# Per-tile instruction orders on every engine, weight products in the gaps, and no dummy matmuls

### What is the reference?

```python
def reference(x, ctx, ...):                                  # x (32, 64, 256), ctx (32, 64, 64)
    x = x + L0_attn(layernorm(x))     # 16 heads, ternary weights, 8-bit activations, softmax
    x = x + L0_xattn(layernorm(x))    # 32 query heads on 8 key/value heads of the context
    x = x + L0_ffn(layernorm(x))      # 64 experts (top 8) and a shared one, all computed here
    x = x + L1_attn(layernorm(x))     # causal, 16 heads
    x = x + L1_xattn(layernorm(x))    # 16 heads, latent keys: chains of weight matrices
    x = x + L1_ffn(layernorm(x))      # 256 -> 768 -> 256, weights rounded to float8_e4m3
    return x
# L1_xattn: scores = x Wq.T w_kc_q W_qr (rope(ctx) W_kr).T per head; out = attn rope(ctx) w_kc_kv.T Wo.T
# float8 rounding of a weight in the kernel: exponent, step, add, subtract, test, guard (VectorE)
```

### What was edited?

- Every loop over tiles is replaced by a written list of per-tile, per-half calls, another one for each engine; softmax signals are kept per tile.
- No dummy matmul is called (252 matmul records before). The fold has four pieces ("a" and "n" apart) with results in places of their own, called between the attention pieces.
- The input is loaded first; constants and context are loaded by ScalarE's queue; the fourth ternary matrix is loaded after some of the fold's weights.
- In the cross and the causal attention the exponential is taken from PSUM after the transpose, in the place of a copy; the cross attention's two halves of heads are normalized together.
- Query/key and value are quantized apart; the quantization has fewer small operations.
- During the expert loop VectorE does 10 rounding pieces (exponent, step of 5 chunks) in pairs 28 to 32, not 12 in pairs 19 to 30. The rest stand in the causal and latent attention.
- The last layer works in 12 units of 128 tokens with four buffers, tile 0 first; layernorms are per tile.

```diff
-WARM = dict(xT=8, qkv=2, qkT=(24, 4), probs=(12, 12, 2, 2), y=4, yT=(8, 8), out=2, cross=3, qT=3, xy=5, xprobs=5, xout=10, route=4, gu=5)
-WARM1 = dict(xT=24, qkv=2, scores=2, probs=4, y=3, yT=7, out=3, q_xT=20, q=3, lprobs=(2, 2, 0, 0), m_xT=20, ffn=5)
 # PE, first attention
-            fold_to(FOLD["qkv"])
-            for u in TILE:
-                keep_warm(WARM["qkT"][u], 7)
-                pe.wait_ge(S.a_qkv, u + 1)
+            attention_qk(0)
+            attention_qk(1)
+            fold_g_piece(1)
+            attention_v(0)
+            attention_v(1)
+            fold_t_piece(0)
+            fold_a_piece(0)
+            qkT(0, 0)
+            fold_t_piece(1)
+            qkT(1, 0)
...
 # ACT
+            def exp_T(u, h, ps_done, n, done):
                 act.wait_ge(ps_done, n)
+                act.activation(half(PT_flat[u], h), half(psW[u], h), ACT.Exp).then_inc(done, 1)
...
 # DVE, expert loop
                 if p + AHEAD < PAIRS:
                     split_lo(p + AHEAD)
-                if p > FFN_PAIR:
-                    round_to(min(p - FFN_PAIR, 2 * FCHUNKS))
+                elif p - (PAIRS - AHEAD) < FCHUNKS:
+                    exponent(p - (PAIRS - AHEAD))
+                    step(p - (PAIRS - AHEAD))
...
 # DVE, causal attention
-            round_to(ROUND["xT"])
+            causal_in(0)
+            exponent(5)
+            causal_in(1)
+            step(5)
+            add(0)
+            subtract(0)
+            guard(0)
+            causal_v(0)
+            add(1)
+            subtract(1)
+            guard(1)
+            causal_v(1)
+            add(2)
+            causal_less_max(0, 0)
...
 # PE, end
-            for m in range(3):
-                ffn_in(m)
-            for m in range(FC):
-                if m + 3 < FC:
-                    ffn_in(m + 3)
-                ffn_out(m)
+            latent_context(1, 1)
+            moe_xT(0, 1)
+            latent_out(1, 1)
+            ffn_in(0)
+            ffn_in(1)
+            ffn_in(2)
+            ffn_in(3)
+            ffn_in(4)
+            moe_xT(1, 1)
+            ffn_in(5)
+            ffn_out(0)
```

More of the change, by code:

```diff
@@ L46 @@
 FFN_PAIR = 18
[L48 to L59, removed]
-WARM = dict(xT=8, qkv=2, qkT=(24, 4), probs=(12, 12, 2, 2), y=4, yT=(8, 8), out=2, cross=3, qT=3, xy=5, xprobs=5, xout=10, route=4, gu=5)
-WARM1 = dict(xT=24, qkv=2, scores=2, probs=4, y=3, yT=7, out=3, q_xT=20, q=3, lprobs=(2, 2, 0, 0), m_xT=20, ffn=5)
+FOLD_HALF = HEADS // 4
+PICKS_AFTER = (5, 8)
 FFN_LOAD = {FFN_PAIR + 2 * c: c for c in range(FCHUNKS)}
@@ L129, in half, with hcount, count @@
     return ap[:, n * h:n * h + n]
-def count(layer, u, h):
-    return 2 * (TILES * layer + u) + h + 1
-HALVES = [(u, h) for u in TILE for h in range(2)]
+def hcount(k, h):
+    return 2 * k + h + 1
+def count(u, h):
+    return 2 * u + h + 1
 def build(nc, x_in, ctx_in, consts, maskb, picks, l0w, router, experts, wproj, wout, wqrT, wkrT, wkcqT, wq,
@@ L147, in sems @@
             return [ctx.enter_context(nc.semaphore(f"{name}{k}")) for k in range(n)]
-        S = Signals(*(ctx.enter_context(nc.semaphore(name)) for name in SIGNALS))
+        S = Signals(*(sems(name, TILES) if name in BY_TILE else ctx.enter_context(nc.semaphore(name)) for name in SIGNALS))
         l0_loaded = sems("l0_loaded", 4)
-        prep_loaded = [dict(zip(PREP_LOADS, sems(f"prep_loaded_half{h}_", len(PREP_LOADS)))) for h in range(2)]
+        prep_loaded = [dict(zip("gtan", sems(f"prep_loaded_half{h}_", 4))) for h in range(2)]
         stage_loaded = sems("stage_loaded", STAGES)
         ffn_loaded = sems("ffn_loaded", FCHUNKS)
-        own_sems = dict(zip(("kernel", "attention", "cross", "causal", "latent", "round"), sems("dve_own", 6)))
+        own_sems = dict(zip(("attention", "causal", "round"), sems("dve_own", 3)))
         PS = ctx.enter_context(nc.psum_tensor("PS", [P, 8, 512], F32))
@@ L320, in chunks @@
                 return [ap[:, k * P:(k + 1) * P] for k in range(n)]
[L322 to L364, removed]
@@ new lines, in fold_t_piece @@
+            def fold_t_piece(m):
+                pe.wait_ge(prep_loaded[m // FOLD_HALF]["t"], 16)
+                pe.wait_ge(S.p_g, m + 1)
+                if m:
+                    pe.wait_ge(S.p_a, m)
+                for j in range(2):
+                    for c in range(2):
+                        last = pe.matmul(ps_ft[:, 64 * j:64 * j + 64], staged["wkcqT"][:, 2 * m + j, P * c:P * c + P],
+                                         fold_g[:, (2 * j + c) * 64:(2 * j + c) * 64 + 64], start=(c == 0), stop=(c == 1))
+                last.then_inc(S.p_t_ps, 1)
@@ L390, in _, with weight_sums @@
[L390 to L396, removed]
-            keep_warm(WARM["xT"], 7)
-            for u in TILE:
+            def weight_sums(lo, hi, before):
+                pe.wait_ge(S.pool_init, 1)
+                pe.wait_ge(S.mags, hi)
+                if before:
+                    pe.wait_ge(S.thresholds, before)
+                pe.matmul(PS[:, 7, lo:hi], ones[:], wmag[:, lo:hi], start=True, stop=True).then_inc(S.sums_ps, 1)
@@ L452, in yT, with probs_T, attention_probs_T, causal_probs_T @@
-            def yT(u, n):
-                pe.wait_ge(S.a_yn, n)
+                    last.then_inc(S.a_s_ps[u], 1)
+            def probs_T(u, h, ready, n, out_signal):
+                pe.wait_ge(ready, n)
+                transposes(half(psW[u], h), chunks(half(E[u], h), 4)).then_inc(out_signal, 1)
+            def attention_probs_T(u, h):
+                probs_T(u, h, S.a_w[u], hcount(0, h), S.a_pt_ps[u])
+            def causal_probs_T(u, h):
+                probs_T(u, h, S.a_sub[u], hcount(1, h), S.a_pt_ps[u])
@@ new lines, in attend @@
+            def attend(u, layer, v, width, h):
+                if h == 0:
+                    pe.wait_ge(S.a_vbd, layer * TILES + u + 1)
+                    pe.wait_ge(S.thresholds, 3)
+                pe.wait_ge(S.a_pt[u], hcount(layer, h))
+                for m in range(4 * h, 4 * h + 4):
+                    for b in range(2):
+                        last = pe.matmul(ps_y[u][64 * b:64 * b + 64, 2 * width * m:2 * width * (m + 1)], PT[u][:, m, 64 * b:64 * b + 64],
+                                         v[u][:, b, m].rearrange("p j d -> p (j d)"), start=True, stop=True)
+                if h:
+                    last.then_inc(S.a_y_ps, 1)
@@ L525, in _ @@
[L525 to L538 removed]
+                if c:
+                    pe.wait_ge(S.x_pt[u], hcount(0, h))
@@ new lines, in _ @@
+            attention_qk(1)
[7 more added lines that the diff above has]
+            qkT(1, 0)
+            fold_a_piece(1)
+            weight_sums(3, 4, 2)
+            scores(0, 0)
+            fold_n_piece(0)
+            scores(1, 0)
+            fold_g_piece(2)
+            fold_t_piece(2)
+            fold_n_piece(1)
+            fold_a_piece(2)
@@ new lines, in _ @@
+            fold_t_piece(4)
+            fold_g_piece(5)
+            fold_a_piece(4)
+            yT(1, 0)
+            query_T(0, 0)
+            fold_n_piece(4)
+            project_out(1, 0, ternp)
+            fold_g_piece(6)
+            fold_t_piece(5)
+            cross_scores(0, 0, 0)
+            cross_scores(0, 0, 1)
+            fold_n_piece(5)
+            fold_a_piece(5)
+            fold_g_piece(7)
+            cross_probs_T(0, 0, 0)
+            query_T(1, 0)
+            fold_t_piece(6)
@@ new lines, in _ @@
+            pe.wait_ge(S.l1_loaded, 16 * 4)
+            causal_xT(0)
+            causal_xT(1)
+            causal_qk(0)
+            causal_v(0)
+            qkT(0, 1)
+            causal_qk(1)
+            causal_v(1)
+            qkT(1, 1)
+            scores(0, 1, mbias)
+            causal_probs_T(0, 0)
+            scores(1, 1, mbias)
+            causal_probs_T(0, 1)
+            causal_attend(0, 0)
+            causal_attend(0, 1)
+            causal_probs_T(1, 0)
+            causal_probs_T(1, 1)
@@ new lines, in _ @@
+            ffn_in(4)
+            moe_xT(1, 1)
+            ffn_in(5)
+            ffn_out(0)
+            ffn_out(1)
+            ffn_in(6)
+            ffn_out(2)
+            ffn_in(7)
+            ffn_out(3)
+            ffn_in(8)
+            ffn_in(9)
+            ffn_in(10)
+            ffn_in(11)
+            ffn_out(4)
+            ffn_out(5)
+            ffn_out(6)
+            ffn_out(7)
+            ffn_out(8)
+            ffn_out(9)
+            ffn_out(10)
+            ffn_out(11)
@@ L859, in _ @@
-            fold_to(FOLD["qkT"])
-            for u, h in HALVES:
-                exp(u, h, S.a_sub, count(0, u, h), S.a_exp)
-                if (u, h) == (0, 1):
-                    fold_to(FOLD["scores"])
-            for u, h in HALVES:
-                pt_copy(u, h, S.a_pt_ps, count(0, u, h), S.a_pt, bias=-MAGIC)
-                if (u, h) == (0, 1):
-                    fold_to(FOLD["probs"])
-            splits = [0]
-            def split_to(n):
-                while splits[0] < n:
```

(265 more changed lines are left out.)

1294 lines of the change are left out of this document (602 added, 692 removed).

### What does the profiler show before the change?

The page is one execution under the profiler, slowest core; times in us unless marked ns, Lnnn a source line. Parts: engine busy times, 40 slices in busy tenths (PEclk is TensorE's granted clock), DMA queues, the critical chain, the costliest instruction groups (busy, mean ns, idle before and its releaser), DMA issues.

```text
span 252.1 us, 4969 instructions; the slowest of 8 cores (240.7 to 252.1 us)
## 1 busy us (share of the span) xinstructions
PE 219.4 (87%) x1896; PEld 175.4 (70%) x1896; DVE 169.6 (67%) x390; ACT 126.9 (50%) x299; POOL 59.9 (24%) x80
## 2 busy tenths in 40 slices
PE   0166799798987999999999999889899899999993
PEld 0154677687844887689888888667755688978781
DVE  1987203957668557158788889998589987581364
ACT  2732109627337325457888785743328712454251
POOL 2700507100100010626344443323213001140100
PEclk9999659999997798589999999999999999999999
DMA  5999999102100250627588985000000000000001
GB/s 154 181 245 315 196 359 313 44 3 75 53 0 3 68 226 1 220 71 214 150 288 287 319 270 187 9 0 0 3 0 3 0 3 1 3 0 0 0 3 42
DMA packets 9431, 27.14 MB, mean 108 GB/s; under 512 B 1216, under 2 KB 2048, under 8 KB 8704
## 3 DMA queue, kind: packets, MB, share of 16 engines
q1 hardware_dynamic: 9120, 25.78, 34.0%
q10 hardware_dynamic: 288, 1.05, 1.3%
HBM read 26.56 MB, written 0.26 MB: 106 GB/s over the span
## 4 chain that ended last, share of the span: by engine, by line
PE 53%; DVE 23%; issue 7%; DMA 7%; SPq 3%; ACT 3%; POOL 2%; POOLq 0%; DVEq 0%; ACTq 0%
PE PS L560 12%; DMA wreg<-woT_dram 7%; PE PS L381 6%; PE PS L586 6%; PE PS L360 4%; PE PS L316 4%; PE PS L349 3%; DVE E L1148 3%; PE PS L664 3%; DVE st L1146 3%; PE PS L363 2%; PE PS L728 2%; DVE wreg L1157 2%; SPq L290 2%; PE PS L505 2%
## 5 line engine op out<-in xcount | busy, mean ns | idle before, releaser
L560 PE MATMUL PS<-xT_hi,wreg 128*128 128x256 f16 x264 | 49.6, 276 | 0.0
L381 PE MATMUL PS<-ones,ident_b 128*128 128x256 bf16 x252 | 38.8, 297 | 0.0
L1089 POOL TENSOR_TENSOR hid<-hid 128x256 f16<-128x256 f32 x33 | 27.7, 839 | 45.7 <-ACT hid L752 45.7
L560 PE MATMUL PS<-xT_lo,wreg 128*128 128x256 f16 x132 | 36.5, 276 | 0.0
L1157 DVE SCALAR_TENSOR_TENSOR wreg<-stage,wreg 128x768 f16<-128x768 f32 x33 | 31.2, 952 | 1.0 <-ACT wreg L752 1.0
L586 PE MATMUL PS<-wreg,hid 128*128 128x256 f16 x198 | 28.2, 273 | 2.4 <-POOL hid L1089 1.6
L381 PEld LDWEIGHTS PS<-ones,ident_b 128*128 128x128 bf16 x252 | 25.4, 106 | 6.4 <-issue 1.3
L560 PEld LDWEIGHTS PS<-xT_hi,wreg 128*128 128x128 f16 x264 | 26.3, 99 | 3.4
L1146 DVE TENSOR_REDUCE st<-PS 128x8 f32<-128x512 f32 x20 | 13.7, 684 | 20.9 <-PE PS L428 14.7
L752 ACT ACTIVATE wreg<-stage 128x768 f16<-128x768 f32 x33 | 27.3, 836 | 0.1
L316 PE MATMUL PS<-cst,E 128*128 128x128 f32 x84 | 14.0, 301 | 12.6 <-ACT E L752 7.5
(11 more groups left out here) (202 smaller groups left out, 397.8 us busy)
## 6 DMA issues: line engine op xcount, KB each, us to landing
stage<-experts_dram SPq DMA_DIRECT2D x33, 384.0 KB, 4.5
wreg<-ffn_w_dram SPq DMA_DIRECT2D x6, 384.0 KB, 5.3
wreg<-wq_dram SPq DMA_DIRECT2D x2, 1024.0 KB, 19.4
wreg<-woT_dram SPq DMA_DIRECT2D x2, 1024.0 KB, 21.7
wreg<-wkcqT_dram SPq DMA_DIRECT2D x2, 768.0 KB, 17.8
wreg<-l0w_dram SPq DMA_DIRECT2D x4, 256.0 KB, 5.2
kq<-picks_dram ACTq DMA_DIRECT2D x2, 512.0 KB, 4.5
wreg<-wqrT_dram SPq DMA_DIRECT2D x2, 384.0 KB, 14.3
```

Of the source, the lines that this page charges most:

```text
L381: pe.matmul(PS[:, bank, 0:256], ident_b[:], ones[:].bitcast(BF16), start=True, stop=True)
L560: last = pe.matmul(ps_gu[s][:, TOK * h:TOK * h + TOK], w16[:, w + off:w + off + P], xT[:, c], start=(k == 0), stop=(k == 5))
L1089: pool.tensor_tensor(b_lo[p % 2], b_h[p % 2], b_hi[p % 2], ALU.subtract).then_inc(S.h_lo, 1)
```

### What were the times without the change?

| | |
|---|---|
| time, median of 3 runs | 251.97 us (251.74 to 252.53) |
| profiled execution, slowest core (5) | span 252.1 us |
| granted TensorE clock of that core, mean | 0.946 |
| engine busy: PE, DVE, ACT, POOL | 219.4, 169.6, 126.9, 59.9 us |
| chain that ended last: PE, DVE, DMA | 53%, 23%, 7% |
| of it the dummy matmuls (PE L381) | 6% |

### What was expected?

Bound in turn by TensorE's full, poorly ordered list, by TensorE then VectorE in the expert loop, and by layer 1's chain of short steps. 252 - 8 - 5 - 4 - 6 + 7 = 236, said 237 us; 226 to 250, 8 times in 10.

### What happened to the run time?

The kernel now needs 4.8% less time.

The kernel after took 241.01 us (median of 6 runs, 238.0 to 260.33), the kernel before, run beside it, 252.25 us. The ratio is 0.952 with a 95% interval of 0.941 to 0.963: faster by about 12 us. In some executions the cores of one die show a lower granted clock and end later (in the one of 260.33 us core 0 has 0.825 on the mean); the ratios are those of the other executions, so a median can differ from them a little.

The account below looks back on a forecast made before the run.

Parts of the forecast that it names:

- The way to a slower kernel that it named: Layer 1 and cross attention: without dummies the clock stays low, doubling 30 to 40 us of matmul time; some 256 us, slower 0.12.
- The front of the first attention: First attention: transposes wait behind fold pieces and 24 dummies; two short fold pieces stand there instead, 8 us less.
- The rest up to the experts: After the first attention's front: overlapped tiles, one ScalarE step fewer per cross softmax, fold pieces in waits; 5 us less.
- The clock: Causal and early latent attention: without dummies TensorE's real work is near half the time; low clock costs about 7 us.
- The stretch that it took as its model: 20 to 30 us before: real work near half the time, granted clock began to fall, to 0.76 in the next 15 us.
- The expert loop: Expert loop: rounding pieces on VectorE make a pair 2.60 us, not 2.07; over about 8 pairs 4 us go away.
- The feed-forward in 12 units: Layer 1's end: feed-forward starts on tile 0 while tile 1 is normalized; part of some 6 us less.
- the 6 us of layer 1: Layer 1: per-tile order, exponential in the copy's place and feed-forward starting on tile 0 give some 6 us.
- the front of the causal attention stays: Layer 1: ten rounding pieces stand ahead of the causal scores as before, so that front stays; no gain counted.

### Why was the prediction right, and where its terms were not?

The prediction of 237 us in 226 to 250 us held (241.01 us), and so did the direction. The sum was right to 4 us partly by luck: the 7 us that it set aside for a low clock behind the experts did not come, and some 8 us came for one ahead of them, on which it had not reckoned. The way to a slower kernel that it named, a clock that stays low without dummies (256 us), is real in the old order: there it gave 268.5 us.

**The main cause of the outcome** is that the new orders need no dummies: they fill TensorE's waits with real work, ahead of the experts and behind them, and so keep most of the clock. With the dummies alone taken from the kernel before, in the old orders, the time was 268.5 us (ratio 1.060, so some 15 us slower than before); with the new orders and no dummies either it is 241 us (0.952), some 27 us less. So the whole gain is from the rest of the change, and none from the removal. By the medians of the eight cores in the two profiles 12.7 us of the difference come from ahead of the experts, 2.4 from the experts and 11.5 from behind them. That the fold's pieces in TensorE's waits carry much of it is borne out by one run: with the last six of the eight fold steps of the new kernel run as one block ahead of the experts, all else as after, it took 286.4 us, 45 us more. The attention part was no shorter without them (57 us against 55 on a core with few low stretches), and the block ran at half clock for 46 us. But the kernel before has its pieces between the steps of the attention too, so what their new places add to the old is not shown, and neither is what the per-tile lists, the exponential in the place of a copy and the smaller quantization are worth apart. These were not run by themselves and stay open.

**The front of the first attention, forecast 8 us.** The first scores came 7.1 us earlier on the slowest cores (40.4 to 33.3 us), so the reading of dummies and fold pieces ahead of a ready operand was right: GpSimd had it ready at 28.8 us before and at 28.9 after. The step from there to the end was taken for granted: in the kernel before, with fold pieces and dummies moved from ahead of the first scores, these started some 5 us earlier, the first expert matmul came no earlier (median 100.8 us, before 99.9), and the end 3.4 us earlier with an interval that includes none (ratio 0.968 to 1.004). Starting the transposes alone earlier showed no gain (255.1 us beside 252.2, and 250.0 beside 250.2 for the fastest execution of each). The work that stood in front has to go somewhere.

**The rest up to the experts, forecast 5 us.** Measured 2.3 us on the slowest core (66.3 to 64.0 us). On the other cores before, most took 60.0 to 62.8 us; after, six took 63.4 to 64.1 us and the two that escaped the low clock 55.5. So the order brought 5 to 7 us there, as forecast or a little more, and a loss of 8 us to the clock was missed, which took it back on six cores.

**The clock, forecast to cost 7 us in the causal and latent attention.** This is the step that failed. The forecast took TensorE's real work there to be near half of the time, as in the old order, and in the old order that holds: with the dummies alone taken out, the part behind the experts took 79 us on seven of eight cores in place of 71.3. In the new order TensorE has more to do there. From 200 to 210 us it was busy for 9.5 us with real work at a granted clock of 0.92, where 4.8 of 9.5 us had been dummies, and the part behind the experts took 67.4 to 68.8 us, so 2.5 to 3.9 us less than before where the forecast had 6 off and 7 on. The stretch that it took as its model, 20 to 30 us before, was another case: there the clock fell behind a single wait of 3.75 us for weights. The cost came in the first attention instead, which the forecast counted as filled by the fold: between 41 and 43 us five of eight cores fell to 1.2 GHz for 17 to 20 us, in the second of two waits of 0.52 and 1.02 us, and a sixth had not yet risen and stayed there. Eight dummy matmuls put into these two waits removed the stretch on seven of eight cores, and the part from the first scores to the experts fell from 64 to 56 us. The Trainium skill, page "TensorE: Matmul & The Clock Gate", section "A second HAM failure mode: psum-queue depth-cycling", tells of frequent short idle times between groups of matmuls that make the clock go back and forth. The traces agree in so far as the clock fell in a short wait (the second of 0.52 and 1.02 us), but here the clock did not go back and forth: it stayed low for 17 to 20 us in which TensorE had no wait to speak of (busy for 17.9 of 18 us), and for all of the 46 us of the block with its waits of half a us.

**The expert loop, forecast 4 us.** The slowest cores show 1.0 us for the stage (74.1 to 73.1). Put back alone into the new kernel, the rounding pieces cost 3.7 us in all and 2.9 us in the loop. The slope was read rightly (2.60 us a pair on VectorE's side, 2.07 on TensorE's), but the forecast multiplied it by eight pairs of the chain. From the first to the last start of its first matmuls the loop before took 69.5 us on five cores and 70.6 on the slowest, and after 68.3 to 68.6 us on seven, nearly TensorE's own pace (33 pairs of 2.07 us are 68.3). So 1.2 us could be won on most cores, and 2.3 on the slowest. The splits run five pairs ahead, which would let VectorE be late for some pairs at no cost; that was not tested by itself. Nor do the two sizes fit together: the same pieces cost 2.9 us of loop in the new kernel and 1.2 in the old, so something else in the new lists makes the loop slower with them, which no run shows.

**The feed-forward in 12 units,** part of the 6 us of layer 1, gave nothing that can be seen at the end: 12.6 us from its first matmul to the end before and after. The gains of layer 1 lie in the causal attention (2.1 us) and, where the clock holds, in the latent one (2.0 us). That the front of the causal attention stays was right (eleven rounding pieces stand ahead of the scores in both kernels, not ten, and from the addition to the first subtraction of a maximum it takes 13.0 us before and 13.5 to 13.9 after); the gain lies behind it, where the tiles go apart and the exponential stands in the copy's place, two changes that were not run apart.

### What carries over to other kernels?

Dummy matmuls that keep the clock up mark where real work is wanted: independent matmuls in these waits can pay twice, for their own time and for the clock. Taking such dummies away without filling the waits made this kernel some 15 us slower, though they had been 6% of its chain, and work that is taken out of the waits and run as a block with short waits of its own can run at half clock to its end (46 us here). Before counting on an earlier start of a chain, name the place where the work that stood ahead of it will stand now.

### What did the runs show of the hardware?

- In the kernel after, cores 1 and 4 have the same list and the same times up to 36.3 us and then went apart: core 4 was at full speed at 42 us and stayed there, core 1 fell at 41.2 us, in the same wait of 1.02 us, and core 0 had not yet left half speed when it came to this place. A clock so near its edge spreads the cores by 8 to 11 us (228.2 to 239.2 us), and the slowest sets the time. The Trainium skill, page "TensorE: Matmul & The Clock Gate", section "What's actually happening", says that the monitor behind the gate watches in windows that run free of the kernel; that fits the spread, though no run here shows the windows.
- The recorded clock is not always the clock. Core 0 of the kernel after is granted 1.00 from 30 to 60 us, while a group of eight fold matmuls (L347) takes 1.90 us there, as on core 1 at 0.50, and 1.03 us later at full speed:

```profile
30.00:60.00 30.00, 29.48 (x169) 23.20 (x169) 18.00 (x47) 13.43 (x33) 7.48 (x7) 1.00 0.45 156
```

```profile
50.60 1.90 PE PS L347 x8
...
62.17 1.03 PE PS L347 x8
```

  (windows and chain of core 0). The same holds for all eight cores at 28 us: 1.00 is recorded, and four transposes take 1.06 us, where they took 0.60 us at 37.5 us in the kernel before. The Trainium skill, page "TensorE: Matmul & The Clock Gate", section "Seeing it yourself", warns that the clock gate's events in such traces have been seen to be unreliable on trn2, and the trace agrees. The duration of a known group of matmuls is the safer reading.
